# Second attention and quantised gated FFN of a two-layer network: two blocks of instructions written as one

**Trace summary.** The page is one execution under the profiler, slowest core; times in us unless marked ns, Lnnn a source line. Parts: engine busy times, 40 slices in busy tenths (PEclk is TensorE's granted clock), DMA queues, the critical chain, the costliest instruction groups (busy, mean ns, idle before and its releaser), DMA issues. The chain is left out here.

```text
span 613.1 us, 15672 instructions
## 1 busy us (share of the span) xinstructions
PE 522.1 (85%) x5603; PEld 327.0 (53%) x5604; DVE 477.5 (78%) x1175; ACT 405.1 (66%) x867; POOL 317.7 (52%) x414
## 2 busy tenths in 40 slices
PE   2887999999999987997767899999689999996344
PEld 2343788888888866887633455455323333333103
DVE  2996899999999952678747677777688999966696
ACT  3672999999999983566723455555337888884334
POOL 1630888888888885454103688888533111113002
PEclk9895999999999997999957999999758999997555
DMA  9000000000000003300004300000000000000001
GB/s 227 17 1 0 3 3 4 4 3 4 3 3 3 4 3 114 137 1 2 0 1 54 51 8 16 18 16 14 13 5 14 13 4 2 2 3 0 1 1 68
DMA packets 12256, 12.85 MB, mean 21 GB/s; under 512 B 4939, under 2 KB 10582, under 8 KB 11830
## 3 DMA queue, kind: packets, MB, share of 16 engines
q1 hardware_dynamic: 12182, 11.88, 7.9%
HBM read 7.55 MB, written 1.05 MB: 14 GB/s over the span
## 5 line engine op out<-in xcount | busy, mean ns | idle before, releaser
L445 POOL TENSOR_TENSOR p_lo<-p,p_hi 128x512 f16<-128x512 f32 x128 | 147.8, 1157 | 39.2 <-ACT p L417 34.5
L1367 DVE TENSOR_REDUCE neg_max<-wide 128x2 f32<-128x512 f32 x128 | 84.1, 684 | 5.3 <-PE wide L1271 3.4
L1347 ACT ACTIVATE arena_v<-wide 128x512 f32<-128x512 f32 x128 | 76.3, 599 | 15.6 <-PE wide L1289 12.4
L415 ACT ACTIVATE p_hi<-wide 128x512 f16<-128x512 f32 x128 | 76.4, 597 | 12.0 <-PE wide L364 8.1
L459 DVE TENSOR_REDUCE neg_max<-wide 128x4 f16<-128x1024 f32 x64 | 78.3, 1224 | 5.6 <-PE wide L342 1.3
L1102 ACT ACTIVATE arena_v<-wide 128x256 f32<-128x256 f32 x128 | 49.0, 383 | 49.6 <-PE wide L1067 35.7
L1204 POOL TENSOR_TENSOR mix<-mix,arena_v 128x256 f32<-128x256 f32 x96 | 69.9, 728 | 16.8 <-DVE arena_v L1160 5.4
L417 ACT ACTIVATE p<-wide 128x512 f32<-128x512 f32 x128 | 77.0, 602 | 0.0
L1160 DVE SCALAR_TENSOR_TENSOR arena_v<-arena_v,gate,wide 128x256 f32<-128x256 f32 x128 | 58.6, 478 | 23.1 <-ACT arena_v L1102 19.7
L383 PE MATMUL wide<-arena_v,p_hi 128*128 128x65 f16 x512 | 54.7, 195 | 4.3 <-POOL p_lo L445 4.0
L1065 PE MATMUL wide<-arena_v,zt_halves 128*128 128x512 f16 x128 | 50.0, 391 | 7.4 <-PEq L675 4.1
(11 more groups left out here) (271 smaller groups left out, 1343.7 us busy)
## 6 DMA issues: line engine op xcount, KB each, us to landing
shift_rows<-neg_max_t SPq DMA_DIRECT2D x128, 0.5 KB
arena_v<-in_f_w SPq DMA_DIRECT2D x1, 2048.0 KB, 8.0
arena_o<-ctx_halves SPq DMA_DIRECT2D x12, 128.0 KB
arena_v<-arena_o SPq DMA_DIRECT2D x96, 16.0 KB
xres<-in_x SPq DMA_DIRECT2D x1, 1024.0 KB, 8.8
out<-xres SPq DMA_DIRECT2D x4, 256.0 KB, 2.2
arena_o<-in_ctx_t SPq DMA_DIRECT2D x1, 768.0 KB, 5.8
arena_v<-in_ctx_tok SPq DMA_DIRECT2D x1, 768.0 KB, 4.5
```

Of the source, the lines that this page charges most:

```text
L415: nc.scalar.activation(p_hi[:, s % RING, cols], score_bank[s % 2][:, cols], ACT.Exp, scale=SCALE0)
L445: nc.gpsimd.tensor_tensor(p_lo[:, s % RING, cols], p32[:, s % 2, cols], p_hi[:, s % RING, cols], ALU.subtract).then_inc(lo_ready, 1)
L1347: nc.scalar.activation(p1[:, s % RING1, :], score_bank[s % 2][:, :], ACT.Exp, scale=SCALE1).then_inc(p1_ready, 1)
L1367: nc.vector.tensor_reduce(neg_max1[:, g, QT * j:QT * j + QT], max_bank[s % 2][:, :].rearrange("p (q k) -> p q k", q=QT), AX.X, ALU.max, ne ...
```

**Timings so far.**

| what | value |
|---|---|
| time, median of 3 runs | 614.59 us (613.37 to 614.64) |
| the profiled execution's own time | 615.05 us |
| its span in the trace | 613.1 us |
| busy over the span: PE / DVE / ACT / POOL | 85% / 78% / 66% / 52% |
| FFN block: first instruction on DVE | 558.87 us |

**Reference program.**

```python
def _L1_xattn_ref(x, xf, ...):                # x is already normalised; 16 heads of 8 numbers, xf: 256 rows a batch
    q = (layernorm(x) @ q_w + q_b).reshape(B, T, H, dh); k, v likewise from xf
    att = jnp.einsum('bthd,bnhd->btnh', q, k) / np.float32(np.sqrt(dh))
    w = jax.nn.softmax(att, axis=2)
    return jnp.einsum('btnh,bnhd->bthd', w, v).reshape(B, T, D)
def _act_fake_quant(x, clip_factor):
    scale = jax.nn.sigmoid(clip_factor) * jnp.max(jnp.abs(x)) / QMAX        # one maximum over the whole array
    return jnp.clip(_ste_round(x / scale), -QMAX - 1.0, QMAX) * scale
def _L1_ffn_ref(x, clip_x, clip_down, w_gate, w_up, w_down):
    xq = _act_fake_quant(x, clip_x[0])
    gate = jnp.einsum('bsh,ih->bsi', xq, _weight_fake_quant(w_gate))        # 352 hidden units
    up = jnp.einsum('bsh,ih->bsi', xq, _weight_fake_quant(w_up))
    h = _act_fake_quant(jax.nn.silu(gate) * up, clip_down[0])
    return jnp.einsum('bsi,hi->bsh', h, _weight_fake_quant(w_down))
...
x = x + _L1_xattn_ref(_layernorm(x), ctx_768, ...)
x = x + _L1_ffn_ref(_layernorm(x), ...)
```

**Patch.** Two blocks become one. Into the attention's steps go the normalisation of each finished batch (GpSimd, the last batch on VectorE), its transposes (TensorE, with the copy out of PSUM on ScalarE), its maximum (VectorE), the transposes of the weights (TensorE, with copies on ScalarE at steps 34 to 46) and the sigmoids of the clip factors, now by an exponential. A maximum over partitions whose result nobody reads is put ahead of the attention on GpSimd. In the FFN the transposed x is read from SBUF, its rounding is split between VectorE and ScalarE, the hidden numbers go in 6 units of 1024 columns instead of 12 of 512, GpSimd does the products of two units, and ScalarE does part of the rounding. The last two of the four additions to x go from GpSimd to VectorE. Some semaphores elsewhere are merged, with the same order of work. The core of the diff:

```diff
 # attention, TensorE, at each step s (and in `back`: wait(pe, z3t_read, (s + LAG_YT - LAG_Z3 + 3) // H1))
+                    if s in WEIGHTS_AT:
+                        weights_back(WEIGHTS_AT.index(s))
+                    u = s - LAG_Z3
+                    if u % H1 == H1 - 4 and there(b, u):
+                        n = u // H1
+                        pe.wait_ge(z3_ready, n * QT + QT)
+                        pe.wait_ge(y1t_read, (s - LAG_YT - 2) // 4 + 1 if n < B - 1 else U // 4)
+                        for q in range(QT):
+                            last = nc.tensor.transpose(yt_bank[:, S + P * q:S + P * q + P], z3[:, n * QT + q, :], ident[:, :])
+                        last.then_inc(z3t_done, 1)
 # attention, ScalarE
+                    if s - 1 in WEIGHTS_AT:
+                        weights_out(WEIGHTS_AT.index(s - 1))
+                    u = s - LAG_Z3 - 1
+                    if u % H1 == H1 - 4 and there(b, u):
+                        n = u // H1
+                        act.wait_ge(z3t_done, n + 1)
+                        nc.scalar.activation(grid[:, S * n:S * n + S], yt_bank[:, S:2 * S], ACT.Copy).then_inc(z3t_read, 1)
 # attention, VectorE: statistics of a batch, then their means and variances, then its maximum
+                    u = s - LAG_FINISH - 2
+                    if u % H1 == H1 - 4 and there(b, u):
+                        for t in range(u // H1 * QT, u // H1 * QT + QT):
+                            nc.vector.bn_aggr(mv[:, t, :], stats[:, t, :]).then_inc(norm3, 1)
+                        nc.vector.tensor_scalar(var_eps[:, two], mv[:, two, 1], LN_EPS, None, ALU.add).then_inc(norm3, 1)
+                    u = s - LAG_Z3
+                    if u % H1 == H1 - 4 and there(b, u):
+                        nc.vector.tensor_reduce(x_tops[:, n:n + 1], z3[:, n * QT:n * QT + QT, :], AX.XY, ALU.max,
+                                                apply_absolute_value=True).then_inc(x_topped, 1)
 # attention, GpSimd
+                def normal(n):
+                    two = slice(n * QT, n * QT + QT)
+                    pool.wait_ge(norm3, 5 * n + 5)
+                    nc.gpsimd.tensor_tensor(rstd[:, two], var_eps[:, two], minus_half[:, two], ALU.pow).then_inc(rs3, 1)
+                    if n < B - 1:
+                        for t in range(n * QT, n * QT + QT):
+                            nc.gpsimd.tensor_scalar(z3[:, t, :], xres[:, t, :], mv[:, t, 0:1], rstd[:, t:t + 1],
+                                                    ALU.subtract, ALU.mult).then_inc(z3_ready, 1)
+                nc.gpsimd.memset(warm[:, :], 0.0).then_inc(x_reduced, 1)
+                nc.gpsimd.partition_all_reduce(warm[:, 1:2], warm[:, 0:1], P, bass.bass_isa.ReduceOp.max)
 # FFN, VectorE and ScalarE: x on the grid
+                act: for n in (1, 2): nc.scalar.activation(grid[:, chunk(n)], grid[:, chunk(n)], ACT.Copy, scale=x_inv, bias=MAGIC)
+                to_grid(0); clamp(0); x_q[:, 0:512] = chunk(0) - MAGIC; clamp(1); clamp(2); to_grid(3); clamp(3)
 # FFN, hidden numbers: 12 units of 512 (gate, up, product, maximum) become 6 of 1024
-                for n in range(UNITS_H):          # UNITS_H = FT * CH = 12
-                    pe.wait_ge(xq_ready, CH)
-                    nc.tensor.matmul(banks[4 + 2 * (n % 2)][0:p, :], gu_t[:, 0, ...], x_q[:, 512 * c:512 * c + 512], ...)
-                    nc.tensor.matmul(banks[5 + 2 * (n % 2)][0:p, :], gu_t[:, 1, ...], x_q[:, 512 * c:512 * c + 512], ...)
+                for m in range(UNITS_H):          # UNITS_H = 2 * FT = 6
+                    for side in range(2):
+                        for k in range(2):        # waits for the chunk c that it reads alone
+                            last = nc.tensor.matmul(wide[2 * (m % 2) + side][0:p, 512 * k:512 * k + 512], gu_t[:, side, ...], ...)
+                DVE: product(0) top(0) product(2) top(2) top(1) product(4) top(4) product(5) top(3) top(5)
+                POOL: for m in (1, 3): nc.gpsimd.tensor_tensor(place(m), up_copy, gated[0:p, m % 2, :], ALU.mult)
 # FFN, rounding of the hidden numbers and the end
+                ACT: hidden_grid(1..4), off-grid of unit 2, hidden_grid(5)   (Copy with scale h_inv, bias MAGIC)
+                DVE: grid of unit 0; clamp of each unit; off-grid of each unit but 2
+                DVE: for c in range(CH): scale_out(c); if c >= 2: add_out(c)
+                POOL: for c in range(2): xres += y_part          # was range(CH - 1)
```

More of the change, by code:

```diff
@@ L1236, in cross_ffn_network, with products @@
         LEAD_MAX, LEAD_SHIFT, LAG_PV, LAG_Y, LAG_YT, LAG_FINISH = 14, 8, 5, 8, 10, 11
+        LAG_Z3 = LAG_FINISH + 5
+        CLIPS_AT, WEIGHTS_AT = 57, (34, 38, 42, 46)
+        ON_POOL = (1, 3)
+        def products(m):
+            return sum(i not in ON_POOL for i in range(m + 1))
         SCALE1 = float(DH1) ** -0.5
@@ new lines, in cross_ffn_network, with place @@
+        on_grid, act_grid, last_out_ready, xq_first, z3t_read, up_read, hidden_pool = (
+            sem(n) for n in ("on_grid", "act_grid", "last_out_ready", "xq_first", "z3t_read", "up_read", "hidden_pool"))
+        h_grid, hq_act, hq_dve, y3_done, y3_read, out_ready, stored, h_chain = (
+            sem(n) for n in ("h_grid", "hq_act", "hq_dve", "y3_done", "y3_read", "out_ready", "stored", "h_chain"))
+        def place(m):
+            return hidden[0:height[m % FT], m % FT, 1024 * (m // FT):1024 * (m // FT) + 1024]
@@ new lines, in weights_back @@
+                def weights_back(n):
+                    if n == 0:
+                        pe.wait_ge(w6, 38)
+                    pe.wait_ge(shift1_read, (WEIGHTS_AT[n] + LEAD_SHIFT) // 4 + 1)
+                    for i in range(FT):
+                        p, at = height[i], P + P * i
+                        if n < 2:
+                            last = nc.tensor.transpose(shift_bank[:, at:at + p], gu_raw[0:p, n, i, :], ident[0:p, 0:p])
+                        if n == 2:
+                            last = nc.tensor.transpose(shift_bank[0:p, at:at + D], wd_raw[:, P * i:P * i + p], ident[:, :])
+                    if n == 3:
+                        last = nc.tensor.matmul(shift_bank[:, P:P + D], ones[:, :], wd_diag[:, :], start=True, stop=True)
+                    last.then_inc(wt_done, 1)
@@ new lines, in _ @@
+                for s in range(-LEAD_MAX, U + LAG_Z3 + 1):
+                    step(0, s)
+                pe.wait_ge(wt_read, 4)
+                for m in range(UNITS_H):
+                    i, half = m % FT, m // FT
+                    p = height[i]
+                    wait(pe, gated_ready, m - 1)
+                    if m >= 2:
+                        if m - 2 in ON_POOL:
+                            pe.wait_ge(up_read, ON_POOL.index(m - 2) + 1)
+                        else:
+                            pe.wait_ge(hidden_ready, products(m - 2))
+                    for side in range(2):
+                        for k in range(2):
+                            c = 2 * half + k
+                            if c == 0:
+                                pe.wait_ge(xq_first, 1)
+                            else:
+                                pe.wait_ge(xq_ready, c)
+                            last = nc.tensor.matmul(wide[2 * (m % 2) + side][0:p, 512 * k:512 * k + 512],
+                                                    gu_t[:, side, P * i:P * i + p], x_q[:, 512 * c:512 * c + 512],
+                                                    start=True, stop=True)
+                        last.then_inc(gu_done, 1)
@@ new lines, in _ @@
+                for c in range(CH):
+                    half = c // 2
+                    pe.wait_ge(hq_dve, (2, 5)[half])
+                    pe.wait_ge(hq_act, 1)
+                    if c == 0:
+                        pe.wait_ge(h_maxed, UNITS_H)
+                    for j in range(4):
+                        t = 4 * c + j
+                        for i in range(FT):
+                            p = height[i]
+                            last = nc.tensor.matmul(banks[4 + c][:, P * j:P * j + P], hidden_q[0:p, i, P * t:P * t + P],
+                                                    wd_t[0:p, i, :], start=(i == 0), stop=(i == FT - 1))
+                    last.then_inc(y3_done, 1)
@@ new lines, in _, with chunk @@
+                for s in range(-LEAD_MAX, U + LAG_Z3 + 2):
+                    step(0, s)
+                def chunk(n):
+                    return slice(512 * n, 512 * n + 512)
+                act.wait_ge(x_chain, 3)
+                for n in (1, 2):
+                    nc.scalar.activation(grid[:, chunk(n)], grid[:, chunk(n)], ACT.Copy, scale=x_inv[:, 0:1],
+                                         bias=MAGIC).then_inc(act_grid, 1)
+                for n in range(1, CH):
+                    act.wait_ge(grid_ready, n + 1)
+                    nc.scalar.activation(x_q[:, chunk(n)], grid[:, chunk(n)], ACT.Copy, bias=-MAGIC).then_inc(xq_ready, 1)
@@ new lines, in _ @@
+                act.wait_ge(x_chain, 5)
```

(79 more changed lines are left out.)

385 lines of the change are left out of this document (173 added, 212 removed).

**Outcome.** New time over old: 1.0108, so slower.

The changed kernel took 625.54 us (617.62 to 632.09, four runs) against 614.59 us. The ratio is 1.0108 with a 95% interval of 1.0069 to 1.0148; it leaves out the two longest executions, whose granted clock was lower, while the medians of all stand at 1.018. Run again beside the first experiments it took 624.37 us (622.26 to 626.67), a ratio of 1.0147 (1.0091 to 1.0202). So the change made the kernel slower by 1 to 2%, where 607 us was forecast. 22 further executions of the kernel before lie between 611 and 617 us; the changed one scatters by 14.

The account below looks back on a forecast made before the run. The prediction took a serial chain to bound the FFN and saw TensorE busy for all 50 us in the attention. 614.6 - 13 + 6 gave about 607.5 us; it predicted 607 us, range 601 to 612 us.

Parts of the forecast that it names:

- the price of the new work in the attention: Attention: the work put into a full TensorE was forecast to give back 6 us.
- the account of the FFN: FFN at the end: 13 us in all to go, about 10.5, 1.5 and 1 us from its three parts.
- the 24 operations: Attention: transposes of seven batches and of the weights on TensorE, 6.6 us at most, at 4.4 us for 16.
- half a microsecond a batch: Attention: what waits of the in-order TensorE for GpSimd's power and normalisation could add.
- the clock there is full: Attention: TensorE's clock taken as full, given with the waits as ground for putting 6 us.
- ten per cent free: Attention: VectorE's room, read from 44.92 us busy of 50.
- strongest way to a slower time: Attention: TensorE stands about 1.5 us at each of seven batches, growth 16 us, 617.5 us; slower by over 0.2%: 0.06.
- The part before the first Silu: FFN's first instruction to first Silu: 18.4 us, estimated 8 us after the change, so about 10.5 us go.
- The hidden stretch: FFN, 17.7 us to the second maximum over partitions: about 1.5 us go, waits for GpSimd's products eating most.
- Rounding and output: FFN, 14.8 us to the end of the last addition: about 1 us goes, ScalarE's help partly spent by larger units.

**Why the prediction was wrong.**

The kernel became slower because the attention, where TensorE had been busy without a gap, grew by 21.97 us (81.12 to 103.09 between its first and last batch statistics), while the FFN gave back only 9.54. The direction was missed at one term, the price of the new work in the attention; the account of the FFN was off in a second.

**The attention, put at 6 us and measured at 22.** The prediction took 6 us for the 24 operations that enter a full TensorE, and said that waits "could add half a microsecond a batch; the clock there is full". The operations alone were put at up to 6.6 us, so its sum held nothing for the waits. Both clauses failed, and so did the reading that VectorE had room.

- *The waits.* TensorE stood for GpSimd's normalised tiles for 1.0 to 1.2 us a batch on average, 7.0 us in all by its products and 8.5 us by its weight loads. The prediction priced the power and the normalisation in no sum of their own. GpSimd took 0.79 us for a tile for which VectorE had taken 0.34 us in the kernel before, and 0.71 us for the power, so 2.4 us for a batch. The transposes stand three steps behind the means and variances; at 12.18 us for 16 steps that is an estimated 2.3 us. With the transposes set four steps later, and the same work, the kernel took 613.3 us instead of 624.4, and TensorE no longer stood for GpSimd.
- *The clock.* The full clock was not a property of the stretch: it depended on what TensorE did there. In the trace of the changed kernel the granted clock fell to its lower level, 0.50 or 1.2 GHz, in stretches near 480, 510 to 520 and 530 to 540 us, each after TensorE had stood 1.27 to 1.32 us for the tiles; the four other waits, of 0.48 to 1.27 us, were followed by no fall. With four useless transposes put into each of those waits, the clock stayed at 1.00 and the kernel took 619.6 us, 4.7 us less, with 28 operations more; the attention's 103.09 us became 96.36. The Trainium skill, "TensorE: Matmul & The Clock Gate", Part 1, says that a monitor of TensorE's activity gates its clock between half and full rate; the traces agree, with 0.50 and 1.00. Which of the waits are followed by a fall differs between executions, and this is the likely reason for the scatter of 617 to 632 us: with the added work it shrank to 3.5 us.
- *The work.* Without the transposes of tiles and weights in the steps, the attention took 85.34 us, against 90.30 with only the waits for GpSimd removed (88.53 with the weights taken out as well). So the operations, and the waits for the banks of PSUM that they share with the attention's own work, are worth 5.0 us. This is what the 6 us of the prediction meant, and it was about right.
- *VectorE.* The prediction read it as ten per cent free, from 44.92 us of 50. That row runs into the stretch where VectorE's maxima of the scores end; up to 540 us it was busy for 39.00 us of 40 (the rows of the kernel before, ten us each; VectorE's busy time is the third behind the length):

```profile
500.00:510.00 10.00, 10.00 (x120) 3.56 (x114) 9.73 (x24) 8.38 (x20) 1.50 (x6) 1.00 0.02 4
510.00:520.00 10.00, 10.00 (x119) 3.46 (x117) 9.77 (x22) 8.67 (x21) 1.99 (x8) 1.00 0.01 2
520.00:530.00 10.00, 10.00 (x118) 3.62 (x115) 9.72 (x22) 8.67 (x21) 1.50 (x6) 1.00 0.01 2
530.00:540.00 10.00, 10.00 (x119) 3.51 (x117) 9.78 (x22) 8.59 (x20) 1.50 (x6) 1.00 0.02 4
540.00:550.00 10.00, 10.00 (x106) 3.44 (x102) 5.92 (x17) 8.53 (x20) 1.88 (x7) 1.00 0.01 2
```

So VectorE had about 0.3 us free in a batch of 12.18 us, and the change gives it 0.8 (0.24 us for the means, 0.17 for the variances, 0.42 for the maximum). With every transpose out of the steps a batch in the middle still takes 12.49 us, and 12.4 with VectorE's maxima out too.

In order, by the traces: clock 6.7 us (103.09 to 96.36), waits 6.1 (96.36 to 90.30), work and shared banks 5.0 (90.30 to 85.34), VectorE's maxima of the batches 0.9 (85.34 to 84.41), and 3.3 us left. Each figure is from one trace, and two traces of the changed kernel differ by 1.25 us. The split between clock and waits is rough, since the added transposes filled part of the waits. Of the 3.3 us, 1.1 lie in the first five batches of the stretch and 2.2 in the last two. VectorE's means and variances in the steps, and the transposes that now lie behind the last scores, are the candidates; neither was taken out alone, and this stays open.

The prediction had named the waits as its strongest way to a slower time: TensorE standing 1.5 us at each of seven batches, 617.5 us, with no fall of the clock. It gave a slower kernel 6 in 100. The chain that makes a tile (power, then two tiles, one after the other, on GpSimd) was not laid beside the few steps that TensorE leaves for it.

**The FFN, put at 13 us and measured at 9.5.** The part before the first Silu was to lose 10.5 us and lost 7.0. The difference is the maximum over partitions: from VectorE's maximum to the scale of x it takes 5.15 us where it took 1.56. GpSimd spends 5.5 to 6.0 us before such a call after other operations. In the kernel before that ran beside VectorE's normalisation, and 1.14 us of it stood in the chain; now the power of the last batch ends just ahead of the call, and 4.66 us stand in the chain. The call put ahead of the attention was no help: without it the kernel took 624.9 us and the gap was 5.0 us. With the maximum taken by TensorE and VectorE instead (a transpose, a maximum over the row, a product with a row of ones) it took 1.58 us. The Trainium skill, "GPSIMD Engine Reference", section 2.1, gives about 6 us for the first call to a freshly loaded kernel, with no visible instruction. The 5.5 to 6.0 us agree in size; that a load fills them no run here shows.

The other two terms held within 0.6 us. The hidden stretch gave 2.05 us, where 1.5 was forecast; GpSimd's products, whose gain the prediction expected waits to eat, were worth nothing measurable (with all transposes out of the steps, 605.5 us without them and 604.5 with). Rounding and output gave 0.5 us, where 1 was forecast.

**What was right in the idea.** The FFN's chain was worth shortening. With the transposes and the weights behind the last scores, the maxima over partitions by TensorE and VectorE's maxima late, the kernel takes 603.0 us, 1.7% less than the one before (ratio 0.983, 0.979 to 0.987).

**What to carry to other kernels.**

Work moved from an idle stretch into a pipeline pays twice if the engine that bounds the pipeline must wait for it: lay the producer's durations on its own engine beside the steps of delay that the consumer gives it, and add steps until there is slack; one number was worth 11 us here. A bounding TensorE that stands still may lose its clock as well, so a wait can cost more than its length (here 7.0 us of waits and what followed them cost 12.8 us, 103.09 to 90.30), and the same kernel scatters. Read an engine's free time from a stretch that ends before its work runs out: over 50 us VectorE seemed ten per cent free, over the 40 us before its maxima ran out it was 2.5 per cent. Before work is moved into the full stretch at all, see whether its end (where the leading stage has run out) has free time on the same engines.

**What the runs showed of the hardware.**

- Useless work made the kernel faster: 28 transposes in TensorE's seven waits of 0.5 to 1.3 us kept the granted clock at 1.00 and took 4.7 us off (624.4 to 619.6 us).
- GpSimd's way back from the maximum over partitions cost at least as much as the way there: 5.8 us before the early call and 7.5 us before the next tensor_scalar behind it, while copies between the two ran at once. A call early keeps nothing ready once other operations have run. With an ordinary product between the calls the second waits again: 5.94 us from the last product to the hidden maximum, of which 0.90 us stood in the chain. In the kernel before, where GpSimd ran nothing between its two calls, the second began 0.09 us after its operand was ready.
- GpSimd's tensor_scalar on a 128x128 tile with a mean and a factor per partition took 0.79 us, VectorE's 0.34 us.
